# Half-array score products in the attention, and the first expert begun block by block, in a four-layer kernel on one Trainium2 core

## The chip, the core and the metric

The program runs on one NeuronCore of a Trainium2 chip. The metric is the device time of one execution in microseconds (us); before the change the median of three runs is 1733.72 us (1733.39 to 1739.96). TensorE (PE) multiplies matrices into the accumulation banks `ps`, VectorE (DVE) and ScalarE (ACT) read and write those banks and the on-chip memory, GpSimd (POOL) works on the on-chip memory alone, SyncE (SP) starts transfers.

## What is computed

One sequence of 2048 tokens with 128 features passes through four residual layers, all in float32 by the reference:

```python
x = x + _L0_attn_ref(_layernorm(x), ...)     # delta-rule memory, 16 heads of 8, chunks of 128
x = x + _L0_ffn_ref(_layernorm(x), ...)      # 8 experts, the best 2 of a softmax gate, SwiGLU 128->256->128
x = x + _L1_attn_ref(_layernorm(x), ...)     # softmax attention, 16 query heads of 64, one shared key and value head
x = x + _L1_ffn_ref(_layernorm(x), ...)      # 128->512->128, relu
```

The second attention is the large part:

```python
q = (x @ Wq + bq).reshape(B, S, H, DK)
k = x @ Wk + bk
v = x @ Wv + bv
scores = jnp.einsum('bshd,btd->bhst', q, k) / np.sqrt(DK)
w = jax.nn.softmax(scores, axis=-1)
out = jnp.einsum('bhst,btd->bshd', w, v).reshape(B, S, H * DV)
```

and the gate of the experts:

```python
scores = jax.nn.softmax(x @ gate_w.T, axis=-1)
top_scores, sel = jax.lax.top_k(scores, K)       # K = 2 of 8
```

## The kernel before, in words

Each engine has a program of its own, written out by hand; semaphores tie them together. What an engine does next is therefore fixed: an instruction that waits holds up all that stands behind it on the same engine. Tokens are handled in `NB` = 4 blocks of 512 (`BT`).

**The experts** (`two_experts`, line 1275, on PE). After the first layer's output is added to `x` (DVE, line 907), DVE takes the statistics of each block (752, 758, 761), POOL the inverse root (412), DVE normalises (771), PE transposes (1129), ACT copies to `xnT` (574) and to the 16-bit `xhigh` (614), POOL forms the rest `xlow` (487). PE then forms the gate logits (1254) for all blocks. All eight experts are computed for all tokens. For each expert PE forms eight pieces (`n` = 0 to 7, two halves of the hidden size for each block), each with six 16-bit products of 512 columns (1270 to 1272), ACT applies silu (624), DVE multiplies (953), and after two pieces PE projects down (1263) and DVE adds the block with its gate weight `gatew` (945). Between the logits and the first line 953 DVE works out `gatew`: softmax (919 to 924), then the rank of each expert by comparing all pairs of experts, 128 x 1024 elements an operation (927 to 932), then 933 and 936. POOL splits each expert's weights into a 16-bit value and rest (474, 477, 480) when they have landed; SP loads them, the first two after `x_added` of all blocks. PE starts the experts when `xlow` of all four blocks is there.

**The attention** (`attention`, 64 heads of 512 queries: 4 blocks by 16 query heads, called c). For each head PE forms the transposed scores in 8 steps j, each of two key tiles (256 keys by 512 queries) in two banks; ACT exponentiates a step (`pr`, line 648); POOL adds the steps up (seven adds, line 524, and one fold, 529) for the denominators; PE multiplies with the values (`weigh_values`, 1377, four key tiles in a call). For float16 products to be exact enough, key and query are each split in a high and a low part of 64 rows; `khl` holds the key's high part over its low part, `qhh` the query's high part twice. One product over 128 rows (1325, 1339) thus gives high times high plus low times high. The term high times low comes from `kh1` (POOL's copy of the high key part, lines 491 and 502) and `qlm`. The row maximum has to be subtracted from the scores. In even steps it is the 65th row of `qlm` against a constant row of `kh1` (1329); in odd steps ACT writes it into the banks first (658) from `minus_max`, PE adds 1339 and then 1350 and 1351, which use the upper and the lower 64 rows of the array for the two key tiles. The maxima themselves come from approximate scores: `max_pair` (1364) makes two products, one in each half of the array's rows, DVE reduces them (985), eight times a head and one to two heads ahead; DVE joins them (993), SP stores them (355), loads them again as `minus_max` (357) and as the row of `qlm` (358).

In each quarter of a head PE's order is: an even score step, an odd one, `max_pair`, `weigh_values`, `max_pair`. Once a head come the denominators (1384), once in two heads the next queries (1411), once in eight heads the projection of the group (1397, 1405). The loop over blocks of queries is a hardware loop of three turns of 16 heads, with 8 heads ahead of it and 8 behind.

ACT may exponentiate step j of a head only when POOL has added step j of the head before (`exp_step` waits for `pool_acc`): PE and ACT can run up to about one head ahead of POOL, not more. PE's `denominators` of a head waits for POOL's fold of it.

## Time and profile before

| | |
|---|---|
| median of 3 runs | 1733.72 us (1733.39 to 1739.96) |
| the profiled execution, its own time | 1724.46 us |
| its span, first to last instruction | 1722.7 us |
| PE busy | 1602.0 us (93%) |
| POOL busy | 1337.7 us (78%) |
| DVE busy | 1127.7 us (65%) |
| ACT busy | 959.1 us (56%) |
| mean granted clock of TensorE | 0.976 |

The profiled execution lies 9.3 us below the median of the runs. Busy shares are means over stages: up to about 247 us the program is in the first layer, to about 423 us in the experts, to about 1678 us in the attention, and then in the last layer. A matmul is shown longer than its place in the pipeline: what counts is the distance between the starts of successive ones.

### The profile page before, as it was taken

What the parts mean: (1) busy time and instruction counts of PE and PEld (TensorE: products, weight loads), DVE (VectorE), ACT (ScalarE), POOL (GpSimd) and SP (SyncE); (2) the same over time, 40 slices, a digit from 0 to 9 for tenths busy, and PEclk for the clock granted to TensorE, in tenths of its full rate; (3) what the DMA queues carried; (4) which work ended last, traced back from release to release, by engine and by line L of the source; (5) the groups of instructions that cost most, each with busy time, mean ns of one, the idle gap of its engine ahead of it and who ended that gap; (6) DMA issues with size and microseconds to landing.
All of it is one profiled execution on the core that took longest, in us unless ns stands there. A gap on an engine that the chain in (4) does not pass through costs nothing.

```text
span 1722.7 us, 28927 instructions
## 1 busy us (share of the span) xinstructions
PE 1602.0 (93%) x9896; PEld 690.3 (40%) x9896; DVE 1127.7 (65%) x1604; ACT 959.1 (56%) x1155; POOL 1337.7 (78%) x701
## 2 busy tenths in 40 slices
PE   3899988999799999999999999999999999999988
PEld 2798875666322222332232223223222322323336
DVE  6996565557666667666755776676677577677612
ACT  4000103333477776676666766676666676678752
POOL 5895223211499999999988998998899899899990
PEclk8999997999799999999999999999999999999999
DMA  2111101000100121112112111210210121111100
GB/s 79 37 24 29 40 21 28 20 18 11 24 13 13 16 41 16 17 14 38 14 16 39 16 16 13 41 13 13 40 16 13 15 42 17 13 24 27 16 4 25
DMA packets 60896, 40.16 MB, mean 23 GB/s; under 512 B 28720, under 2 KB 55888, under 8 KB 60752
## 3 DMA queue, kind: packets, MB, share of 16 engines
q1 hardware_dynamic: 60320, 38.10, 12.3%
q8 instruction: 81, 1.33, 0.4%
q14 instruction: 63, 0.52, 0.2%
q10 hardware_dynamic: 432, 0.21, 0.1%
HBM read 25.26 MB, written 4.37 MB: 17 GB/s over the span
## 4 chain that ended last, share of the span: by engine, by line
PE 64%; DVE 16%; issue 8%; DMA 6%; POOL 3%; ACT 3%; DVEq 0%; SPq 0%; POOLq 0%; ACTq 0%
PE ps L1377 20%; PE ps L1364 6%; DVE cmax L985 5%; PE ps L1325 4%; PE ps L1339 4%; PE ps L1263 3%; PE ps L1329 3%; DMA minus_max<-maxima 3%; DMA maxima<-m 3%; PE ps L1350 2%; POOL acc L524 2%; PE ps L1214 2%; PE ps L1156 2%; DVE osum L1006 2%; PE ps L1411 2%
## 5 line engine op out<-in xcount | busy, mean ns | idle before, releaser
L524 POOL TENSOR_TENSOR acc<-acc,pr 128x1024 f32<-128x1024 f32 x382 | 908.5, 2378 | 67.7 <-ACT pr L648 34.0
L985 DVE TENSOR_REDUCE cmax<-ps 128x1 f32<-128x1024 f32 x512 | 626.4, 1224 | 318.2 <-PE ps L1364 313.7
L648 ACT ACTIVATE pr<-ps 128x1024 f32<-128x1024 f32 x512 | 497.8, 1021 | 274.2 <-PE ps L1329 265.1
L1377 PE MATMUL ps<-pr,vt 128*64 128x512 f32 x2048 | 495.9, 604 | 11.5 <-DVE osum L1006 8.5
L658 ACT ACTIVATE ps<-minus_max 128x1024 f32<-128x1024 f16 x256 | 263.2, 1028 | 86.1 <-DMA minus_max<-maxima 79.4
L1364 PE MATMUL ps<-khh,qhh 64*128 64x512 f16 x1024 | 205.3, 397 | 35.8 <-DVE cmax L985 33.6
L1377 PEld LDWEIGHTS ps<-pr,vt 128*64 128x64 f32 x2048 | 129.3, 136 | 262.6 <-issue 223.3
L1325 PE MATMUL ps<-qhh,khl 128*128 128x512 f16 x512 | 198.0, 387 | 4.8 <-issue 4.8
L1329 PE MATMUL ps<-qlm,kh 65*128 65x512 f16 x512 | 196.0, 383 | 0.0
L524 POOL TENSOR_TENSOR acc<-pr 128x1024 f32<-128x1024 f32 x64 | 150.6, 2353 | 8.7 <-ACT pr L648 8.7
L1339 PE MATMUL ps<-qhh,khl 128*128 128x512 f16 x512 | 154.0, 382 | 3.5 <-ACT ps L658 3.0
L1364 PEld LDWEIGHTS ps<-khh,qhh 64*128 64x128 f16 x1024 | 58.8, 109 | 221.8 <-DVE cmax L985 159.4
L1351 PE MATMUL ps<-qlow,khigh 64*128 64x512 f16 x256 | 99.6, 389 | 0.0
L1350 PE MATMUL ps<-qlm,kh 64*128 64x512 f16 x256 | 99.5, 389 | 0.0
L624 ACT ACTIVATE act<-ps 128x512 f32<-128x512 f32 x64 | 38.2, 597 | 101.9 <-PE ps L1272 90.1
L1325 PEld LDWEIGHTS ps<-qhh,khl 128*128 128x128 f16 x512 | 50.0, 98 | 95.7 <-issue 64.1
L474 POOL TENSOR_TENSOR ew<-ew,wscale 128x512 f32<-128x512 f32 x8 | 8.5, 1057 | 100.2 <-DMA ew<-in_ew 100.2
L529 POOL TENSOR_TENSOR acc<-acc 128x512 f32<-128x512 f32 x63 | 80.3, 1274 | 4.9
L1339 PEld LDWEIGHTS ps<-qhh,khl 128*128 128x128 f16 x512 | 48.7, 98 | 70.8 <-ACT ps L658 13.8
L463 POOL TENSOR_TENSOR amat<-amat,eye 128x256 f32<-128x256 f32 x32 | 23.2, 725 | 68.4 <-DVE amat L873 68.4
L446 POOL TENSOR_TENSOR qprod<-ukk,qdots 128x1024 f32<-128x1024 f32 (+7 forms) x44 | 63.1, 1461 | 14.1 <-DVE qdots L847 14.1
L412 POOL TENSOR_TENSOR rstd<-var,minus_half 128x4 f32<-128x4 f32 x16 | 16.5, 1033 | 66.6 <-DVE var L761 66.5
(181 smaller groups left out, 1965.8 us busy)
## 6 DMA issues: line engine op xcount, KB each, us to landing
minus_max<-maxima SPq DMA_DIRECT2D x64, 128.0 KB, 3.9
share<-inverses SPq DMA_DIRECT2D x14, 512.0 KB, 5.9
qhh<-qhh SPq DMA_DIRECT2D x64, 64.0 KB, 1.9
qlow<-qlm SPq DMA_DIRECT2D x64, 64.0 KB, 1.9
scratch<-ukk SPq DMA_DIRECT2D x32, 96.0 KB, 1.9
sub<-scratch SPq DMA_DIRECT2D x64, 48.0 KB, 1.8
ew<-in_ew SPq DMA_DIRECT2D x24, 128.0 KB, 2.2
x<-in_x SPq DMA_DIRECT2D x4, 256.0 KB, 5.6
```

The source lines that it names most:

```text
L524: nc.gpsimd.tensor_tensor(acc[:, c % 2, :, :], first, pr[:, j, :, :], ALU.add).then_inc(pool_acc, 1)
L529: nc.gpsimd.tensor_tensor(acc[:, c % 2, 0, :], acc[:, c % 2, 0, :], acc[:, c % 2, 1, :], ALU.add).then_inc(folded, 1)
L648: nc.scalar.activation(pr[:, j, :, :], ps[:, 2 * (j % 2):2 * (j % 2) + 2, :], ACT.Exp).then_inc(p_ready, 1)
L658: nc.scalar.activation(ps[:, 2:4, :], minus_max[:, c % 2, :].unsqueeze(1).broadcast_to([P, 2, BT]), ACT.Copy, scale=MSPLIT).then_inc(place ...
L985: V.tensor_reduce(cmax[:, c % 2, i // 2, i % 2:i % 2 + 1], ps[:, at:at + 2, :].rearrange("p b c -> p (b c)"), AX.X, ALU.max).then_inc(mx_f ...
L1325: mm(bank(a), khl[:, keys], qhh[:, slot, :], start=True, stop=False)
L1329: last = mm(bank(a), kh1[:, keys], qlm[:, slot, :], start=False, stop=True)
L1339: mm(bank(2 + a), khl[:, keys], qhh[:, c % RING, :], start=False, stop=False, skip_group_check=True)
L1350: mm(bank(2), kh1[0:DK, keys[0]], qlm[0:DK, slot, :], start=False, stop=True, skip_group_check=True)
L1351: mm(bank(3), khigh[DK:2 * DK, keys[1]], qlow[DK:2 * DK, slot, :], start=False, stop=True, skip_group_check=True).then_inc(st_ready, 1)
L1364: last = mm(bank(at + a), qhh[half, c % RING, :].rearrange("d (p t) -> d t p", t=TPB)[:, i // 2, :], khh[half, m * BT:(m + 1) * BT], start ...
L1377: last = mm(ps[DK * a:DK * (a + 1), OB, :], vt[:, t, :], pr[:, t // 2, a, :], start=(t < 2), stop=(t >= KT - 2))
```

## The change

**All score products in half arrays.** `kh1`, `qlm` and `khigh` are gone. A second key array `klh` holds the low part over the high part; SP makes it from `khl` with eight transfers of half a block each (before: four, to `khigh`). `half_products` makes one product for the even key tile in the upper 64 rows of the array and one for the odd key tile in the lower 64 rows. An even step is now high x high, low x high, high x low and a fourth pair that subtracts the maximum: 64 equal rows of the constant `ones16` (1.0) against the 64 rows of `minus_max`. An odd step is the first three of these pairs onto ACT's maximum. The transfer of the maximum's row into `qlm` is gone; the even step of j = 0 waits for `low_doubled` and for `minus_in` in place of `ql_ready` and `max_in`.

**Expert 0 begun block by block.** PE transposes two blocks, begins expert 0, and takes blocks 2 and 3, and the gate logits, between its pieces. SP loads the first experts and POOL splits them before the second normalisation, not after it. DVE's gate arithmetic stands between lines 953 of expert 0, and finds the best two by two maxima over 128 x 128 elements in place of the ranks; expert 0's additions come later, in expert 1.

The diff, cut:

```diff
@@ sync @@
-            sp.wait_ge(x_added, NB)
+            sp.wait_ge(qo_sbuf, SUB)
...
                 sp.dma_start(minus_max[:, c % 2, :], maxima[0, :].partition_broadcast(P)).then_inc(minus_in[c % 2], 16)
-                sp.dma_start(qlm[DK:DK + 1, c % RING, :], maxima).then_inc(max_in[c % 2], 16)
...
-            for b in range(NB):
+            def swap_keys(b, half):
                 cols = slice(BT * b, BT * (b + 1))
-                sp.wait_ge(kh_ready, b + 1)
-                sp.dma_start(khigh[DK:2 * DK, cols], khl[0:DK, cols]).then_inc(khigh_in, 16)
+                sp.wait_ge((kh_ready, kl_ready)[half], b + 1)
+                sp.dma_start(klh[DK * (1 - half):DK * (2 - half), cols],
+                             khl[DK * half:DK * (half + 1), cols]).then_inc(keys_swapped, 16)
@@ gpsimd @@
-            for b in range(NB):
-                rsqrt_rows(2, b)
...
             split_expert(0, 0, 0, True)
+            split_expert(1, 1, 0, True)
+            rsqrt_rows(2, 0)
             for b in range(NB):
+                if b < NB - 1:
+                    rsqrt_rows(2, b + 1)
                 pool.wait_ge(xhigh_ready, b + 1)
...
-            split_expert(1, 1, 0, True)
             pool.wait_ge(ew_split, 2)
-            nc.gpsimd.memset(kh1[DK:DK + 1, :], MSPLIT).then_inc(klm_ones, 1)
...
-            for b in range(NB):
-                pool.wait_ge(kh_ready, b + 1)
-                cols = slice(BT * b, BT * (b + 1))
-                nc.gpsimd.tensor_copy(kh1[0:DK, cols], khl[0:DK, cols]).then_inc(klm_ones, 1)
@@ scalar @@
+            save_block(0)
+            save_block(1)
+            silu(0, 0)
+            save_block(2)
+            silu(0, 1)
+            silu(0, 2)
+            silu(0, 3)
+            save_block(3)
+            silu(0, 4)
+            silu(0, 5)
             act.wait_ge(w_in, W_REST)
             act.wait_ge(shift_ready, 1)
             nc.scalar.activation(probs[:, :, :], probs[:, :, :], ACT.Exp).then_inc(gate_exp, 1)
-            with act.Fori(0, EXPERTS) as e:
+            silu(0, 6)
+            silu(0, 7)
+            with act.Fori(1, EXPERTS) as e:
@@ vector @@
+            def first_of(places, values):
+                step(V.tensor_reduce(r1[:, :], values, AX.X, ALU.max))
+                step(V.tensor_tensor(pick[:, :, :], values, over_e(r1[:, :]), ALU.is_equal))
+                step(V.tensor_tensor(pick[:, :, :], pick[:, :, :], falling, ALU.mult))
+                step(V.tensor_reduce(r1[:, :], pick[:, :, :], AX.X, ALU.max))
+                step(V.tensor_tensor(places, pick[:, :, :], over_e(r1[:, :]), ALU.is_equal))
...
-            V.tensor_tensor(cmp_gt[:, :, :, :], other, own, ALU.is_gt)
-            step(V.tensor_tensor(cmp_eq[:, :, :, :], other, own, ALU.is_equal))
...
-            step(V.tensor_reduce(rank[:, :, :], cmp_gt[:, :, :, :], AX.X, ALU.add))
...
@@ tensor @@
+                    if n == 1:
+                        transpose_xn(2, 2, 6)
+                    if n == 3:
+                        transpose_xn(2, 3, 7)
+                    if n == 5:
+                        gates()
...
+            def half_products(at, c, j, keys, queries, first=False, last=False, placed=False):
+                for a, cols in enumerate(key_tiles(j)):
+                    half = slice(DK * a, DK * (a + 1))
+                    done = mm(bank(at + a), keys[a][half, cols], queries[half, c % RING, :], start=first, stop=last,
+                              skip_group_check=placed)
+                return done
+
+            k_high, k_low = (khl, klh), (klh, khl)
+
             def scores(turn, c, j):
...
-                for a, keys in enumerate(key_tiles(j)):
-                    mm(bank(a), khl[:, keys], qhh[:, slot, :], start=True, stop=False)
-                    if j == 0 and a == 0:
-                        pe.wait_ge(ql_ready, turn * HEADS + c + 1)
-                        pe.wait_ge(max_in[c % 2], turn * (8 * HEADS) + 16 * (c // 2 + 1))
-                    last = mm(bank(a), kh1[:, keys], qlm[:, slot, :], start=False, stop=True)
+                half_products(0, c, j, k_high, qhh, first=True)
+                half_products(0, c, j, k_low, qhh)
+                if j == 0:
+                    pe.wait_ge(low_doubled[c % 2], turn * (8 * HEADS) + 16 * (c // 2 + 1))
+                half_products(0, c, j, k_high, qlow)
+                if j == 0:
+                    pe.wait_ge(minus_in[c % 2], turn * (8 * HEADS) + 16 * (c // 2 + 1))
+                for a in range(2):
+                    half = slice(DK * a, DK * (a + 1))
+                    last = mm(bank(a), ones16[half, :], minus_max[half, c % 2, :], start=False, stop=True)
                 last.then_inc(st_ready, 1)
...
-                    mm(bank(2 + a), khl[:, keys], qhh[:, c % RING, :], start=False, stop=False, skip_group_check=True)
+                half_products(2, c, j, k_high, qhh, placed=True)
+                half_products(2, c, j, k_low, qhh, placed=True)
```

The order of PE in one quarter of a head, before (the last two rows are the products with the values and `max_pair`):

```order
L1364 MATMUL ps<-khh,qhh 128x512 x2
L1325 MATMUL ps<-qhh,khl 128x512
L1329 MATMUL ps<-qlm,kh 128x512
L1325 MATMUL ps<-qhh,khl 128x512
L1329 MATMUL ps<-qlm,kh 128x512
L1339 MATMUL ps<-qhh,khl 128x512 x2
L1350 MATMUL ps<-qlm,kh 128x512
L1351 MATMUL ps<-qlow,khigh 128x512
L1364 MATMUL ps<-khh,qhh 128x512 x2
L1377 MATMUL ps<-pr,vt 64x512 x4
```

and with the change (1389 is `half_products`, 1411 the maximum, 1435 `max_pair`, 1448 the values):

```order
L1435 MATMUL ps<-khh,qhh 128x512 x2
L1389 MATMUL ps<-qhh,khl 128x512
L1389 MATMUL ps<-qhh,klh 128x512 x2
L1389 MATMUL ps<-qhh,khl 128x512
L1389 MATMUL ps<-qlow,khl 128x512
L1389 MATMUL ps<-qlow,klh 128x512
L1411 MATMUL ps<-minus_max,ones 128x512 x2
...
L1435 MATMUL ps<-khh,qhh 128x512 x2
L1448 MATMUL ps<-pr,vt 64x512 x4
```

The eight score products of a quarter have become fourteen (the row of "..." leaves out the six of the odd step), in seven pairs that follow each other and the `max_pair` on either side without a product over the full array between them.

The order of DVE around the gate, with the change (934 is what 953 was, 945 is expert 0's addition):

```order
L934 TENSOR_TENSOR hidT<-ps,act 128x512 x5
L975 TENSOR_REDUCE r<-ps 128x16
L976 TENSOR_TENSOR probs<-ps,r 128x128
L934 TENSOR_TENSOR hidT<-ps,act 128x512
L979 TENSOR_REDUCE r<-probs 128x16
...
L934 TENSOR_TENSOR hidT<-ps,act 128x512
L984 SCALAR_TENSOR_TENSOR rest<-first,probs 128x128
...
L987 SCALAR_TENSOR_TENSOR gatew<-probs,pick 128x128
L945 SCALAR_TENSOR_TENSOR x<-ps,gatew,x 128x128 x4
```

Six of expert 0's eight line 953 now stand ahead of the gate's arithmetic; eight small operations stand between the seventh and the eighth, and eight more ahead of the first addition.

## Rows read from the trace of the kernel before

**Rows 1.** The page: the span, and busy time of each engine.

```profile
span 1722.7 us, 28927 instructions
PE 1602.0 (93%) x9896; PEld 690.3 (40%) x9896; DVE 1127.7 (65%) x1604; ACT 959.1 (56%) x1155; POOL 1337.7 (78%) x701
```

**Rows 2.** Timeline of PE, one quarter of a head: start, us, what, [idle before <-releaser].

```profile
1002.59 0.41 PE L1364 MATMUL ps<-khh,qhh 64*128 64x512 f16 x2
1002.93 0.39 PE L1325 MATMUL ps<-qhh,khl 128*128 128x512 f16 x1
...
1003.81 0.59 PE L1339 MATMUL ps<-qhh,khl 128*128 128x512 f16 x2
1004.34 0.39 PE L1350 MATMUL ps<-qlm,kh 64*128 64x512 f16 x1
...
1004.57 0.38 PE L1364 MATMUL ps<-khh,qhh 64*128 64x512 f16 x2
1004.88 1.94 PE L1377 MATMUL ps<-pr,vt 128*64 128x512 f32 x8
1006.75 0.41 PE L1364 MATMUL ps<-khh,qhh 64*128 64x512 f16 x2
```

**Rows 3.** Timeline of PE's weight loads at the same place.

```profile
1004.35 0.11 PEld L1364 LDWEIGHTS ps<-khh,qhh 64*128 64x128 f16 x2
```

**Rows 4.** Timeline of POOL: first add of heads 0, 4, 5, 19 and 63, then the last adds.

```profile
459.42 2.36 POOL L524 TENSOR_TENSOR acc<-pr 128x1024 f32<-128x1024 f32 x1 [4.51 <-ACT pr L648]
...
534.96 2.37 POOL L524 TENSOR_TENSOR acc<-pr 128x1024 f32<-128x1024 f32 x1
...
553.64 2.35 POOL L524 TENSOR_TENSOR acc<-pr 128x1024 f32<-128x1024 f32 x1
...
812.11 2.35 POOL L524 TENSOR_TENSOR acc<-pr 128x1024 f32<-128x1024 f32 x1
...
1665.47 2.35 POOL L524 TENSOR_TENSOR acc<-pr 128x1024 f32<-128x1024 f32 x1
1667.96 9.82 POOL L524 TENSOR_TENSOR acc<-acc,pr 128x1024 f32<-128x1024 f32 x4
```

**Rows 5.** POOL's waits in 475 to 1672 us: in total, times, longest.

```profile
POOL acc L524 <- ACT pr L648: 37.1, 29, 2.9
```

**Rows 6.** PE's longest wait in the same stretch.

```profile
PE ps L1364 <- DVE cmax L985: 24.3, 28, 1.2
```

**Rows 7.** The chain of waits where the loop over query blocks turns, and behind it.

```profile
904.56 2.34 issue
...
920.14 3.13 DMA maxima<-m
923.28 3.87 DMA minus_max<-maxima
```

**Rows 8.** The chain of waits from the second normalisation into the experts.

```profile
264.35 3.23 PE ps L1254 x16
267.60 0.30 DVE r L919
...
354.14 0.39 PE ps L1270
...
372.00 0.39 PE ps L1270
```

**Rows 9.** Timeline of all engines at the start of the experts.

```profile
257.64 0.66 PE L1129 MATMUL ps<-ident,xn 128*128 128x128 f32 x4 [2.48 <-DVE xn L771]
...
269.47 0.61 PE L1270 MATMUL ps<-xhigh,whigh 128*128 128x512 f16 x1 [1.90 <-POOL xlow L487]
...
269.92 1.28 ACT L624 ACT_TABLE_LOAD   x1
...
271.71 2.13 DVE L927 TENSOR_TENSOR cmp_gt<-probs 128x1024 f32<-128x1024 f32 x1
...
279.65 1.29 DVE L953 TENSOR_TENSOR hidT<-ps,act 128x512 f32<-128x512 f32 x2 [0.32 <-DVE gatew L936]
```

More of the change, by code:

```diff
@@ L210, in build @@
         q_doubled = [sem(f"q_doubled{b}") for b in range(2)]
-        max_in = [sem(f"max_in{b}") for b in range(2)]
         minus_in = [sem(f"minus_in{b}") for b in range(2)]
@@ L402, in _ @@
             nc.gpsimd.memset(minus_half[:, :], -0.5)
-            step(nc.gpsimd.memset(earlier[:, :, :], 1.0))
-            nc.gpsimd.affine_select(out=earlier[:, :, :], in_=earlier[:, :, :], compare_op=ALU.is_gt, fill=0.0, base=0,
-                                    pattern=[[1, EXPERTS], [-1, EXPERTS]],
-                                    channel_multiplier=0).then_inc(consts, 1)
+            nc.gpsimd.memset(ones16[:, :], MSPLIT / DK)
+            for e in range(EXPERTS):
+                last = nc.gpsimd.memset(desc[:, e:e + 1], float(EXPERTS - e))
+            last.then_inc(consts, 1)
             def rsqrt_rows(k, b):
@@ L903, in _, with add_projection @@
             add_outputs(NRG - 1, SLOTS - 1)
-            for b in range(NB):
+            def add_projection(b):
                 dve.wait_ge(proj_psum, b + 1)
@@ L908, in _, with hidden, add_expert @@
                                 ALU.add).then_inc(x_added, 1)
+            def hidden(e, n):
+                dve.wait_ge(gt_psum, e * UP + n + 1)
+                dve.wait_ge(act1_ready, e * UP + n + 1 + FREE["act1_ready"])
+                V.tensor_tensor(hidT[:, (n // 2) % 2, n % 2, :], ps[:, 2 * (n % 2) + 1, :], act1[:, n % 2, :],
+                                ALU.mult).then_inc(hid_ready, 1)
+            def add_expert(e, b, first=False):
+                n = e * NB + b
+                src = DOWN0[b] if first else 4 + b % 2
+                dve.wait_ge(down_psum, n + 1)
+                dve.wait_ge(down_added, n + FREE["down_added"])
+                for t in range(TPB):
+                    i = TPB * b + t
+                    last = V.scalar_tensor_tensor(x[:, i, :], ps[:, src, t * P:(t + 1) * P],
+                                                  gatew[:, i, bass.ds(e, 1)], x[:, i, :], ALU.mult, ALU.add)
+                last.then_inc(down_added, 1)
@@ new lines, in _ @@
+            hidden(0, 7)
+            step(V.scalar_tensor_tensor(rest[:, :, :], first[:, :, :], -2.0, probs[:, :, :], ALU.mult, ALU.add))
+            first_of(pick[:, :, :], rest[:, :, :])
+            step(V.tensor_tensor(pick[:, :, :], pick[:, :, :], first[:, :, :], ALU.add))
+            step(V.scalar_tensor_tensor(gatew[:, :, :], probs[:, :, :], 1.0 / WSCALE, pick[:, :, :], ALU.mult,
+                                        ALU.mult))
+            add_expert(0, 0, True)
+            for n in range(UP):
+                hidden(1, n)
+                if n < 3:
+                    add_expert(0, n + 1, True)
+                if n in (3, 4):
+                    add_expert(1, n - 3)
+                if n >= 6:
+                    add_expert(1, n - 4)
@@ L1294, in _, with expert_up, first_expert @@
-            two_experts(0, first=True)
-            with pe.Fori(1, EXPERTS // 2) as ep:
-                two_experts(ep)
+            def expert_up(e, n, s):
+                b, j = n // 2, n % 2
+                pe.wait_ge(act1_ready, e * UP + n - 1 + FREE["act1_ready"])
+                project(bank(2 * j), s, 0, j, b).then_inc(up_psum, 1)
+                pe.wait_ge(hid_ready, e * UP + n - 1 + FREE["hid_ready"])
+                project(bank(2 * j + 1), s, 1, j, b).then_inc(gt_psum, 1)
+            def first_expert():
+                transpose_xn(2, 0, 4)
+                transpose_xn(2, 1, 5)
+                pe.wait_ge(ew_in[0], 48)
+                pe.wait_ge(ew_split, 1)
+                for n in range(UP):
+                    if n % 2 == 0:
+                        pe.wait_ge(xlow_ready, n // 2 + 1)
+                    expert_up(0, n, 0)
+                    if n == 1:
[4 more added lines that the diff above has]
+                        gates()
+                    if n % 2 == 0 and n > 0:
+                        expert_down(0, n // 2 - 1, 0, True)
@@ new lines, in one_expert @@
+            def one_expert(e, turn, s, second=False):
+                pe.wait_ge(ew_in[s], turn * 48 + 48)
+                pe.wait_ge(ew_split, e + 1)
+                for n in range(UP):
+                    expert_up(e, n, s)
+                    if n % 2 == 0 and n > 0:
+                        expert_down(e, n // 2 - 1, s)
+                    elif n == 0:
+                        expert_down(e - 1, NB - 1, 1 - s, second)
+            first_expert()
+            one_expert(1, 0, 1, True)
```

143 lines of the change are left out of this document (59 added, 84 removed).

## The prediction

> **What bounds the kernel now.** I read the page first, then the order of time of single engines, then the chain of waits. PE is busy 93% of the span and POOL 78% [rows 1], but POOL hardly works outside the attention, so its share has to be read there. POOL's first add of head 0 starts at 459.42, that of head 63 at 1665.47 [rows 4]: 63 heads in 1206.05 us, 19.14 each. Heads 4 to 5 take 18.68 with no wait shown: that is POOL's own pace, seven adds of 2.36 with a gap behind each, and the fold. Over the first 19 heads (459.42 to 812.11) the mean is 18.56, the first of them with a wait of the start; over the other 44 it is 19.39 [rows 4]. So the attention has two limits close together: POOL at about 18.6 us a head in the first third, something slower after it. POOL waits for ACT's exponentials 37.1 us in all [rows 5]. ACT itself mostly waits for PE, and PE's only large wait is 24.3 us for DVE's maxima [rows 6]. PE is what is slower after head 19.
>
> PE's work in a quarter of a head repeats every 4.16 us (1002.59 to 1006.75) [rows 2]. Four full-array products start 0.22 apart (1002.93 to 1003.81). From `max_pair` in half arrays to the first full product it is 0.34 instead, and from the second line 1339 to the pair 1350/1351 it is 0.32 (1003.81 + 0.21 to 1004.34). From that pair to the next pair of halves it is 0.23 again [rows 2]. So each change between the full array and half arrays costs about 0.11.
>
> **The attention, part by part.** *Steps of the array.* An even step was four full products and is now four pairs; an odd step was two full products and a pair, and is now three pairs. In steps of 0.22 that is seven before and seven after: the number of matmuls grows, the steps don't, if a pair costs 0.22. Rows 2 show such a distance once in a quarter, never seven in a row. Bounds: 0.21 (512 columns at the distance of the two lines 1339) and 0.34 (the dearest step beside them); I take 0.22, the nearest row. What goes is the two changes of array use between `max_pair` and the scores and inside the odd step: 2 x 0.11 = 0.23 a quarter, 0.92 a head, 59 us over 64 heads on PE. The changes around `weigh_values` stay.
>
> *How much arrives.* Only what PE loses against POOL. With 0.92 less, PE's mean pace over the last 44 heads would be 18.47, just below POOL's 18.6. PE and ACT may run nearly a head ahead of POOL, so the dear heads (group projection, loop turn) are paid from that lead, and POOL becomes the limit throughout. After the change, 63 heads take 63 x 18.6, plus 1.0 at the first head, plus 0.9 because in the last turn POOL also has root and shift of three blocks: 1173.7. Gain: 1206.05 - 1173.7 = 32.4 us. It fits under the 37.1 that POOL waits for ACT [rows 5]. Behind the attention nothing moves: POOL's last adds end at 1677.78 [rows 4], and the last layer follows them as before.
>
> *Waits.* The even step of j = 0 now waits for `minus_max`. SP started the row of `qlm` behind that transfer on the same queue, so the old wait was no earlier. The stretch from maximum to landing is 3.13 + 3.87 = 7.0 us [rows 7], begun half a head (9.3 at POOL's pace) ahead of its use, with DVE's last reduction before it; ACT's odd step needs the same data. I cost this at nothing; the cover is PE's work of two quarters, now 0.46 shorter, and if it is gone each head loses that 0.46 again. SP has one transfer less a head and eight for the keys instead of four, all but the last two ahead of the first maximum; those two are needed only from j = 4. POOL loses four copies and a memset that nothing waits for. At the start POOL's constants change by a few small memsets: 0, within 0.3.
>
> **The experts.** Now PE starts the first expert product at 269.47 [rows 9], but DVE is in the gate's arithmetic from 267.60 [rows 8] until its first line 953 at 279.65 [rows 9], with operations over 1024 elements such as 2.13 for one; PE gets two pieces done and stops. From there an expert takes 17.86 (354.14 to 372.00) [rows 8], bound by PE, which the change leaves.
>
> With the change, PE starts expert 0 right behind the transposes of block 1, which before begin at 257.64 and take 0.66 [rows 9]: about 258.3. Block 0's `xlow` is there, since POOL has split both experts during the recurrence. Six products at the distance of 0.43 that 269.47 and after show at half clock give 2.6, so 260.9; DVE now normalises each block ahead of the next one's statistics and has block 3's still to do, 1.7 taken, between 0 and 3. The first line 953 starts at about 262.6: 17.0 earlier. What comes back onto the path: two groups of transposes, 1.3; the gate's 16 products (32 records), of which 16 records take 3.23 [rows 8] at half clock, so 3.5 at full and 6.5 at half: 3.5 taken, since PE is then dense. The gate's arithmetic is now sixteen small operations behind the exponential, 0.33 apart as 919 and 920 are [rows 8], in two parts of 2.6 each, and two table loads of 1.28 on ACT [rows 9]: 7.8 in all, of which PE's lead of two pieces hides some; 3.7 taken, between 0 and 9. Gain: 17.0 - 1.3 - 3.5 - 3.7 = 8.5, between 0 and 12.5. The keys and the first heads follow the experts as before, so it stays.
>
> **Sum.** 32.4 + 8.5 = 40.9. Against the profiled execution's own 1724.46 that is 1683.6; the runs' median lies 9.3 higher, and I forecast there: 1733.7 - 40.9 = **1692.8 us**. About 0.5% (9 us) is what a measurement of this kernel can tell from no change.
>
> **The rivals.**
> *A, the forecast: POOL becomes the limit* (0.60), with 1683 to 1702 of its own.
>
> *B, PE's saving is partly eaten* (0.15). DVE and the maximum's transfers stand in the same circle as PE. At the loop's turn PE has 2.34 without work and the chain then runs through 7.0 of transfers [rows 7], which no cheaper product shortens; a shorter quarter also exposes more of DVE's reductions [rows 6]. If the lead never builds up, half of the attention's gain is left and the experts give 5: 16 + 5 = 21, 1713. For it: at that turn PE loses more than three heads' saving at once. Against: in the first third POOL already was the limit, with PE 0.92 dearer.
>
> *C, POOL is faster than 18.6* (0.11). Its adds last 2.36, and the gaps behind them may shrink when all data waits for it. Then PE's whole 59 comes, less what PE waits: 50 to 59 and 8.5, 1666 to 1675. Against: heads 4 to 5 had data ready and show 18.68.
>
> *D, slower: pairs that don't hide their weight loads* (0.08). Each pair of half arrays needs two new weight loads of about 0.11. In rows 3 those of line 1364 start at 1004.35, while the pair 1350/1351 that began at 1004.34 still runs, so once at least the load is hidden. If in a row of seven the next pair can load only when the one before has gone, each costs 0.33: 7 x 0.11 - 0.23 = +0.54 a quarter, 2.2 a head. Then 44 heads at 21.6 and 19 at about 20 are +95 + 27, less 8.5: about 1847. It decides from a pair of 0.25 upwards (0.23 / 7 = 0.033 more), where PE gains nothing. The Trainium skill, page "TensorE: Matmul & The Clock Gate", section "The mechanism", speaks for this rival: it says that a weight load overlaps matmuls in flight only when its row group differs, and here the next pair has the row groups of the pair before. By that rule the time is this rival's; the load of line 1364 [rows 3], in the same row groups, starts beside the pair in flight and speaks against it.
>
> *E, no change* (0.06): a pair of 0.25 in a row, attention the same, experts 0 to 8.5: 1725 to 1734. That the change doesn't do what it says is part of this: the order of PE shows the pairs adjacent, so they can only fail by their price.
>
> **How the numbers follow.** The range has to hold A, most of B and the better part of C: 1673 to 1715. Left out are D, E and the tails of B and C, about 0.2. Faster by over 0.5%: A, B and C, 0.86; within: E, 0.06; slower: D, 0.08.
>
> **What would show it.** PE's quarter of a head: 3.93 between the starts of `max_pair` where it was 4.16, with pairs 0.22 apart; 4.16 or more means E or D. POOL's heads: 18.6 to 18.7 throughout, also across the loop's turn, with waits for ACT of under 8 us in all; 19 with waits left means B. PE then waits for POOL or ACT over a microsecond a head. `minus_max` should not appear as what PE waits for at the even step. In the experts: first line 1318 at about 258, first attention add 8 earlier than 459.4. The forecast is wrong if POOL is not at its pace, or if its pace depends on what DVE and ACT do beside it, for DVE and POOL are both busier per microsecond then.

## The result and the profile after

The changed kernel takes 1716.85 us (median of 4 runs, 1714.35 to 1722.54) beside 1736.84 for the one before: a ratio of 0.9876, 95% interval 0.9849 to 0.9902. It is faster by some 20 us, where 40.9 were forecast, and 1716.85 lies above the range. The profiled execution took 1714.35 us, only 10 under the profiled one of before, which lay below its own median. In a later call the same kernel took 1701.57 (e15), ratio 0.9826 (0.9807 to 0.9846). Both are results; the runs below narrow down what lies between them and don't settle it.

The page of the changed kernel, span and busy times (against [rows 1]):

```profile
span 1712.6 us, 31797 instructions
PE 1551.2 (91%) x11432; PEld 700.0 (41%) x11432; DVE 1106.5 (65%) x1610; ACT 950.9 (56%) x1149; POOL 1334.2 (78%) x703
```

PE is busy 51 us less. Its timeline over one quarter of a head (against [rows 2]), and its weight loads there (against [rows 3]):

```profile
1003.03 0.41 PE L1435 MATMUL ps<-khh,qhh 64*128 64x512 f16 x2
1003.27 0.38 PE L1389 MATMUL ps<-qhh,khl 64*128 64x512 f16 x1
...
1003.49 0.38 PE L1389 MATMUL ps<-qhh,khl 64*128 64x512 f16 x1
1003.70 0.38 PE L1389 MATMUL ps<-qlow,khl 64*128 64x512 f16 x1
...
1003.92 0.38 PE L1411 MATMUL ps<-minus_max,ones 64*128 64x512 f16 x2
...
1004.78 0.38 PE L1435 MATMUL ps<-khh,qhh 64*128 64x512 f16 x2
...
1007.35 0.41 PE L1435 MATMUL ps<-khh,qhh 64*128 64x512 f16 x2
...
1011.28 0.41 PE L1435 MATMUL ps<-khh,qhh 64*128 64x512 f16 x2
```

```profile
1003.28 0.09 PEld L1389 LDWEIGHTS ps<-qhh,khl 64*128 64x128 f16 x1
1003.49 0.09 PEld L1389 LDWEIGHTS ps<-qlow,khl 64*128 64x128 f16 x1
```

Read the starts: pairs follow each other at 0.21 to 0.22, also seven in a row (1003.27 to 1004.78 is 1.51 for seven steps), and the load of the next pair starts while the pair before is in flight. A quarter without a wait is 3.93 (1007.35 to 1011.28). PE's work got as much shorter as was forecast.

POOL's first adds of head 0 and of head 63 (against [rows 4]):

```profile
454.55 2.35 POOL L529 TENSOR_TENSOR acc<-pr 128x1024 f32<-128x1024 f32 x1 [4.28 <-ACT pr L669]
...
1655.83 2.36 POOL L529 TENSOR_TENSOR acc<-pr 128x1024 f32<-128x1024 f32 x1
```

63 heads take 1201.28 us, 19.07 each, where 1173.7 in all was forecast: 4.8 less than in the profile before. So PE is cheaper and a head is on average hardly shorter.

The average hides how the heads differ. From one first add of POOL to the next, 39 of the 63 heads take at most 18.8 us in either profile, which is POOL's own pace. What the average has above that pace stands in few heads: 18 of over 19 us before, 21 after. In these POOL stands still, for instance behind the projection of a group of heads (3.70 us of PE), before and after:

```profile
884.50 4.79 POOL L524 TENSOR_TENSOR acc<-acc,pr 128x1024 f32<-128x1024 f32 x2 [2.75 <-ACT pr L648]
```

```profile
882.40 4.80 POOL L529 TENSOR_TENSOR acc<-acc,pr 128x1024 f32<-128x1024 f32 x2 [2.75 <-ACT pr L669]
```

By the forecast a lead of PE and ACT over POOL covers such a wait; here it didn't. What holds PE and ACT back is in the waits of 460 to 1665 us: in total, times, longest (against [rows 5, 6]):

```profile
ACT ps L679 <- DMA minus_max<-maxima: 122.5, 56, 3.0
...
POOL acc L529 <- ACT pr L669: 29.7, 23, 2.7
PEld ps L1411 <- DMA minus_max<-maxima: 27.5, 36, 1.4
PE ps L1389 <- ACT ps L679: 25.2, 41, 0.7
PE ps L1435 <- DVE cmax L1032: 23.9, 46, 1.5
...
PE ps L1411 <- DMA minus_max<-maxima: 10.7, 20, 1.0
```

In the same stretch before, ACT waited 75.0 us for `minus_max`, also 56 times, and PE for ACT's maximum only 3.0. The wait of POOL for ACT fell from 37.1 only to 29.7. One such wait, in the timeline of all engines:

```profile
1009.15 0.16 DVE L1040 TENSOR_REDUCE m<-cmax 128x4 f16<-128x8 f32 x1
1009.34 0.32 SPq L355 DMA_DIRECT2D maxima<-m  x1
...
1012.80 0.32 SPq L357 DMA_DIRECT2D minus_max<-maxima  x1
...
1017.02 1.03 ACT L679 ACTIVATE ps<-minus_max 128x1024 f32<-128x1024 f16 x1 [2.41 <-DMA minus_max<-maxima]
...
1017.04 0.39 PE L1411 MATMUL ps<-minus_max,ones 64*128 64x512 f16 x2 [0.41 <-DMA minus_max<-maxima]
...
1018.10 0.39 PE L1389 MATMUL ps<-qhh,khl 64*128 64x512 f16 x1 [0.67 <-ACT ps L679]
```

From the maximum (1009.15) to its landing are 7.87 us; ACT had been idle for 2.41, PE for 0.41. ACT then needs 1.03 to place it, and PE stands a second time, 0.67. The chain of work that ended last, on the page of the profile, says the same of the whole: PE 47%, DVE 22%, DMA 19%, where it was PE 64%, DVE 16%, DMA 6% before.

The start of the experts (against [rows 8, 9]):

```profile
260.92 0.63 PE L1318 MATMUL ps<-xhigh,whigh 128*128 128x512 f16 x1
...
262.48 2.02 DVE L792 TENSOR_SCALAR xn<-x,moments,rstd 128x128 f32<-128x128 f32 x4 [0.53 <-POOL rstd L422]
262.50 1.15 POOL L498 TENSOR_TENSOR xlow<-xnT,xhigh 128x512 f16<-128x512 f32 x1
...
265.81 0.69 DVE L934 TENSOR_TENSOR hidT<-ps,act 128x512 f32<-128x512 f32 x1
...
277.68 3.63 PE L1298 MATMUL ps<-gate,xnT 128*128 128x8 f32 x32
...
282.05 1.28 ACT L641 ACT_TABLE_LOAD   x1 [4.22 <-DVE probs L976]
...
283.67 1.28 ACT L626 ACT_TABLE_LOAD   x1
```

The first line 934 comes at 265.81, 13.8 before the old 279.65, where 17.0 was forecast; 1.4 of the difference is the unchanged first layer ahead of it, which ended that much later in this execution. Deep in the experts the same piece is 4.93 earlier than before (332.18 for 337.11), some 6 against its own stage start.

### The profile page after: what moved, and what is told of

Read it like the earlier page. It is cut to its first block, busy times and chain, and to the rows that moved or that the text cites. A ratio compares the mean times of both kernels' runs of the same rounds, so it can differ in the third digit from the quotient of the medians.

```text
span 1712.6 us, 31797 instructions
## 1 busy us (share of the span) xinstructions
PE 1551.2 (91%) x11432; PEld 700.0 (41%) x11432; DVE 1106.5 (65%) x1610; ACT 950.9 (56%) x1149; POOL 1334.2 (78%) x703
## 4 chain that ended last, share of the span: by engine, by line
PE 47%; DVE 22%; DMA 19%; issue 6%; ACT 4%; POOL 1%; DVEq 0%; SPq 0%; ACTq 0%; POOLq 0%
PE ps L1448 14%; DMA minus_max<-maxima 11%; DVE cmax L1032 10%; DMA maxima<-m 8%; PE ps L1389 5%; PE ps L1435 4%; PE ps L1311 3%; DVE qlow L1045 3%; ACT ps L679 3%; DVE osum L1053 2%; PE ps L1261 2%; PE ps L1203 2%; PE ps L1482 2%; PE ps L1468 1%; PE ps L1318 1%
## 5 line engine op out<-in xcount | busy, mean ns | idle before, releaser
L1448 PE MATMUL ps<-pr,vt 128*64 128x512 f32 x2048 | 495.9, 604 | 22.8 <-DVE osum L1053 15.4
L1389 PE MATMUL ps<-qhh,khl 64*128 64x512 f16 x1024 | 307.4, 378 | 31.4 <-ACT ps L679 25.2
L1389 PE MATMUL ps<-qhh,klh 64*128 64x512 f16 x1024 | 303.2, 378 | 0.0
L1389 PE MATMUL ps<-qlow,klh 64*128 64x512 f16 x512 | 193.5, 378 | 0.0
L1389 PE MATMUL ps<-qlow,khl 64*128 64x512 f16 x512 | 193.5, 378 | 0.0
L1389 PEld LDWEIGHTS ps<-qhh,khl 64*128 64x128 f16 x1024 | 97.0, 99 | 77.3 <-ACT ps L679 42.9
L1389 PEld LDWEIGHTS ps<-qhh,klh 64*128 64x128 f16 x1024 | 96.9, 99 | 53.8 <-issue 0.8
L1411 PE MATMUL ps<-minus_max,ones 64*128 64x512 f16 x512 | 98.2, 379 | 11.2 <-DMA minus_max<-maxima 10.7
L1389 PEld LDWEIGHTS ps<-qlow,khl 64*128 64x128 f16 x512 | 48.3, 94 | 60.5 <-issue 1.0
```

The source lines that it names most:

```text
L1389: done = mm(bank(at + a), keys[a][half, cols], queries[half, c % RING, :], start=first, stop=last, skip_group_check=placed)
L1411: last = mm(bank(a), ones16[half, :], minus_max[half, c % 2, :], start=False, stop=True)
L1448: last = mm(ps[DK * a:DK * (a + 1), OB, :], vt[:, t, :], pr[:, t // 2, a, :], start=(t < 2), stop=(t >= KT - 2))
```

## The experiments

"Before" is the kernel before on the same chip in the same call; "a head" is the mean of 63 between POOL's first adds.

**e1, e2: the parts alone.** e1 is before with `scores` and `klh` of the change, e2 before with `two_experts` and the gate of the change:

```diff
-                    mm(bank(a), khl[:, keys], qhh[:, slot, :], start=True, stop=False)
+                half_products(0, c, j, k_high, qhh, first=True)
...
```

```diff
+                    if n == 1:
+                        transpose_xn(2, 2, 6)
...
```

> The kernel before with the half-array score products alone; the expert stage as before. Theory 1 (a circle bounds the heads: last maxima on DVE, two transfers of 7 to 8 us, ACT's placing, PE's scores, back to the maxima): the cheaper quarter of PE only makes PE and ACT wait longer for minus_max; attention 5 to 15 us shorter, time 0.992 to 0.997 of before. Rival (POOL and PE share the limit as forecast): attention 30 us shorter, 0.982.

> The kernel before with expert 0 begun block by block alone; attention as before. Both theories: the experts end 5 to 8 us earlier and nothing behind them changes: 0.995 to 0.997. If much more than that is missing or added, the two halves of the change act on each other.

e1: 1715.62, ratio 0.9902 (0.9879 to 0.9925), a head 18.90, ACT still waits 107.8 for `minus_max`. The attention is 15.4 us shorter in the profiles, so e1 lies between the two theories, near the first. e2: 1727.88, 0.9965 (0.995 to 0.998), as expected. The two savings add up to 25 us: both parts help, and the attention's 19 against 32.4 is what falls short most.

**e3, e4: the circle cut.** The circle is the ring of waits through the row maximum: PE's products for the maxima, DVE's reductions, the two transfers, ACT's placing, and PE's next scores, behind which come the next products for the maxima. Here a constant tile stands in for the maximum, in the change and in before, and the landing of the true one is waited for a quarter of a head later:

```diff
-                if j == 1:
+                if j == 3:
...
-                    last = mm(bank(a), ones16[half, :], minus_max[half, c % 2, :], start=False, stop=True)
+                    last = mm(bank(a), ones16[half, :], fixed[half, :], start=False, stop=True)
```

> The changed kernel with the circle cut: what is subtracted from the scores is a constant tile, the same size, in ACT's placing and in PE's even steps. The maxima are still computed, stored and loaded with the same transfers, but only waited for one quarter of a head later, by ACT before its second placing of a head. Leaves out the right maximum. Theory 1: POOL's pace of 18.6 a head throughout, attention about 1175 us instead of 1201, time 0.970 to 0.975 of before, POOL waiting for ACT under 12 us. Rival (POOL, with PE's dear heads, bounds already): within 3 us of the changed kernel, 0.987.

> The kernel before with the same cut: constant tile in ACT's placing, a constant row in qlm, the row's transfer left out, minus_max waited for a quarter later. Leaves out the right maximum. Theory 1: what is left is PE's work of 4.16 a quarter and the dear heads; attention 5 to 20 us shorter than before, 0.988 to 0.996, and the difference from the changed kernel with the same cut is most of the 32 us forecast. Rival: 0.999, no change, since the transfers were hidden.

e3: 1696.1, 0.9784 (0.9763 to 0.9805), a gain of 38 us; the ratio expected was 0.970 to 0.975. A head is 18.67, POOL waits for ACT 6.8 in all, and now ACT waits for POOL:

```profile
ACT pr L671 <- POOL acc L531: 79.0, 75, 1.7
...
POOL acc L531 <- ACT pr L671: 6.8, 3, 4.2
```

That is the state the forecast described, 3 us from its time. The wait of 2.75 behind the group's projection is gone, and 6 heads of over 19 us are left: with the circle cut, PE and ACT have their lead. e4: 1708.57, 0.9857 (0.9836 to 0.9879), a head 18.82. I expected less of it (0.988 to 0.996) and missed: the circle already cost before some 26 us. What looked like PE's pace in the profile before was to a good part this. I missed a second time: e4 and e3 were to differ by most of the 32 us, and the 63 heads differ by 9.0 (1185.32 and 1176.32). Without the circle, PE's cheaper quarter is worth no more than that ahead of POOL's pace.

**e7, e8: neither circle nor POOL.** As e3 and e4, with POOL's adds on half the columns:

```diff
-                    nc.gpsimd.tensor_tensor(acc[:, c % 2, :, :], first, pr[:, j, :, :],
+                    nc.gpsimd.tensor_tensor(acc[:, c % 2, 0, :], first, pr[:, j, 0, :],
```

> The changed kernel with the circle cut as in e3, and POOL's adds on half the columns (128 x 512), so that neither bounds. Leaves out the right maximum and half of the denominators' terms. What is left is PE with DVE and ACT beside it. If PE's quarter of 3.93 is worth what it was forecast at, this is 45 to 59 us below e8: about 0.945 of before.

> The same two cuts in the kernel before. PE's quarter of 4.16 is left: a plain head of 17.5, 0.972 to 0.98 of before. If e7 and e8 are equal, PE's saving is eaten by DVE or ACT before POOL or the circle come into it.

e7: 1646.47, 0.9487 (0.9465 to 0.9509). e8: 1684.25, 0.9708 (0.9685 to 0.9731). They differ by 37.8, some 31 without the experts' 6.5, and by 35.8 over the 63 heads of the profiles, against the 59 that PE's 0.92 a head is. My 45 to 59 missed, and e8 lies just under its 0.972 to 0.98. In the chain of work that ended last DVE has 20% in e7 and 11% in e8, PE 74% and 82%. DVE may be what takes the rest, which no run isolates: its share of the chain grows, but the wait of PE's weight loads for DVE's maxima, 180.8 us in e7, is 180.7 in the changed kernel too.

**e6, e11: the circle lengthened** by one more transfer, in the change and in before:

```diff
+                sp.dma_start(maxima, maxima0).then_inc(max_hop, 16)
+                sp.wait_ge(max_hop, turn * (16 * HEADS) + 16 * (c + 1))
```

> The changed kernel with one more transfer in the circle, a copy of the maxima from one place in device memory to another, about 2 us a head. Theory 1: the circle was at POOL's pace or above, so nearly all of it shows: 60 to 120 us more than the changed kernel, 1.025 to 1.06 of before. Rival (transfers hidden): under 10 us more.

> The kernel before with the same extra transfer in the maximum's circle as e6. e6 gave +95 us on the changed kernel (64 heads, some 1.5 us each). Theory 1 (the maximum's circle binds before the change as well, as e4 suggests, with 26 us to win): +70 to +95 us, ratio 1.04 to 1.055. Theory 2 (before the change there is cover for about a microsecond, because the even steps take the maximum as a row and PE is slower): +20 to +60 us, 1.012 to 1.035. Theory 3 (the transfer is hidden before): under +10 us.

e6: 1812.03, 1.0449 (1.0426 to 1.0472). e11: 1817.21, 1.0477 (1.0426 to 1.0527). Both are as the first theory expected. The hop takes 2.7, but `minus_max` then lands in 2.9 instead of 4.3 or 3.9: 1.3 to 1.7 net. A head grew by 1.59 and 1.48. A microsecond more in the circle is thus about a microsecond a head, in both kernels. It is no exact price: the mean granted clock was 0.964 and 0.966 in these two, against 0.980 and 0.976 without the hop, and no run separates PE's slower stretches from the wait itself.

**e5, e14, e9: the circle begun earlier.** All product pairs of the maxima go one place earlier on PE and on DVE:

```diff
                 if after:
-                    pair_max(turn, c + 1, 4)
                     pair_max(turn, c + 1, 5)
                 if c > 0:
                     add_output(turn, c - 1)
...
```

> The changed kernel with the eight max_pair of the coming heads one place earlier on PE and DVE, so that a head's last maxima are formed ahead of the first products with the values and not behind them; nothing is left out. One more max_pair stands ahead of head 0 (1 to 2 us at the start). Theory 1 (circle): the circle begins up to 2 us earlier in heads without low queries, half of that in the others, and of the 20 us that cutting it gave most comes: 0.978 to 0.983 of before. Rival (what counts is how long a transfer takes beside others, or DVE): as the changed kernel, 0.987 to 0.990.

Slower, where 0.978 to 0.983 was expected: 1755.51, 1.0123 (1.0101 to 1.0144). The wait for `minus_max` fell to 19.1 as meant, and two others took its place:

```profile
DVE osum L1053 <- ACT osum L685: 130.8, 60, 3.0
PE ps L1436 <- DVE cmax L1032: 118.7, 119, 1.5
```

DVE's `add_output` waits for ACT's copy of the head before; with one pair less ahead of it, it stood there, the reductions behind it were late, and PE had no free bank. e14 puts two pairs ahead of it again, e9 also moves the low queries behind the last reduction:

```diff
                     pair_max(turn, c + 1, 5)
+                    pair_max(turn, c + 1, 6)
                 if c > 0:
                     add_output(turn, c - 1)
-                if after:
-                    pair_max(turn, c + 1, 6)
...
```

> e5 with one thing altered: DVE's wait for ACT's copy (add_output) behind the pairs 5 and 6, the low queries ahead of the last reduction as in the changed kernel. It tells which half of e9's edit paid. Theory 1 (the place of add_output alone): 1697 to 1708 us, ratio 0.978 to 0.984, DVE's wait for ACT under 30 us. Theory 2 (both are needed; the low queries between pairs hold PE's banks): DVE's wait for ACT falls, but PE's wait for the maxima stays over 60 us and the ratio is 0.99 to 1.01.

> The changed kernel with every product pair of the maxima one place earlier on PE and DVE, as in e5, but DVE now waits for ACT's copy of the head before (add_output) only behind its pairs 5 and 6, and the two low-query operations stand behind the last reduction of the maximum. Theory 1 (e5 lost because DVE's wait for ACT's copy came with one pair less ahead of it, so that PE had no free bank for its pairs; the maximum's circle itself was shortened): the wait of DVE for ACT falls from 129 to under 30 us, PE's wait for the maxima's banks from 117 to under 30, minus_max stays a small wait (under 30 for ACT), and the time is 1697 to 1710, a ratio of 0.978 to 0.985. Theory 2 (any earlier pair costs PE a bank it needs, whatever DVE's order): PE's wait for the maxima stays above 80 us and the time stays at or above that of before, 1.00 to 1.012. Theory 3 (the place of the low-query operations matters more: PE's third pair of a head waits for them): a wait for low_doubled or qlow of over 20 us, 0.99 to 1.00.

e14: 1696.48 (before 1722.77, 0.9848, 0.982 to 0.9877). e9: 1698.71 (before 1732.11, 0.9791, 0.9752 to 0.9831), a head 18.67. DVE's wait for ACT is back at 6.4 in both. Both times are within 1 us of what the first theories expected; that ACT would wait under 30 us for `minus_max` missed in e9, where it is 55.9. The waits of e14, 460 to 1665 us:

```profile
ACT ps L679 <- DMA minus_max<-maxima: 16.3, 9, 2.9
POOL acc L529 <- ACT pr L669: 7.3, 2, 6.2
```

e14 differs from e5 only in the place of `add_output` among DVE's pairs, so that alone decided it. Nothing is left out in e14 or e9, and there POOL is the limit as forecast: 18.71 and 18.67 a head, with POOL waiting 7.3 and 8.8 us for ACT.

**e10, e13, e12: the order of SP.** In e10 only DVE's last reduction goes ahead of the low queries:

```diff
+                    pair_max(turn, c + 1, 7)
+                    row_max(turn, c + 1)
                 if c % 2 == 0 and after > 1:
                     low_query(turn, c + 2)
                     low_query(turn, c + 3)
...
```

> The changed kernel with only DVE's order altered: the last reduction of the maximum ahead of the two low-query operations of every second head, not behind them. Theory 1 (the circle of the maximum binds: what stands in it ahead of the transfers is paid): in every second head the maximum leaves 0.5 to 1.5 us earlier, which gives at most half of that a head: 5 to 20 us less than the changed kernel, ratio 0.977 to 0.985 against before, and less waiting of ACT for minus_max (128 now). Theory 2 (the circle's start is PE's seventh pair and not DVE's order): within 3 us of the changed kernel, 0.986 to 0.990. Rival: the low-query result comes too late for the third pair of a quarter and a new wait takes back what is won, 0.99 or more.

1780.37, 1.0259 (1.021 to 1.0308), where 5 to 20 us less than the changed kernel was expected: the largest miss. DVE and SP in one second head of e10:

```profile
1025.18 0.16 DVE L1040 TENSOR_REDUCE m<-cmax 128x4 f16<-128x8 f32 x1
1025.30 1.53 DVE L1045 SCALAR_TENSOR_TENSOR qlow<-ps,bq,qhh 64x512 f16<-64x512 f32 x2
```

```profile
1026.07 1.76 SPq L338 DMA_DIRECT2D qlow<-qlow  x2
1027.87 0.68 SPq L355 DMA_DIRECT2D maxima<-m  x1
```

The maximum is there at 1025.34, but SP's queue has the low queries' transfers ahead of its store, and these now come after it: the store starts 2.5 later. e13 gives SP the same order, e12 does so on e9:

```diff
+                if follow(turn, c):
+                    store_max(turn, c + 1)
                 if c % 2 == 0 and follow(turn, c) > 1:
                     double_low(turn, c + 2)
                     double_low(turn, c + 3)
                 if follow(turn, c):
-                    place_max(turn, c + 1)
+                    load_max(turn, c + 1)
```

> e10 with the same order of SP. Theory 1 (e10 lost because SP's queue kept the low queries ahead of the store of the maximum, and the low queries came later by the last pair, its wait for PE and the reduction; the maximum therefore left later, not earlier): the loss of e10 turns into a gain, 1700 to 1715 us, ratio 0.979 to 0.988. Theory 2 (e10 lost because the low queries' bank came free later, or because PE's queries came late): it stays at 1760 to 1785, 1.015 to 1.03, with the waits for minus_max much reduced but another wait grown.

> e9 with SP's order matched to DVE's: SP stores the maximum, issues the two transfers of the low queries while the store is on its way, and then loads minus_max. In e9 SP still waited for the low queries ahead of the store, 1.6 us after the maximum was there, in every second head. Theory 1 (that wait of SP stands in the circle and e9 still loses by it): ACT's wait for minus_max falls from 56 to under 25 us and the time is 2 to 10 us under e9, ratio 0.973 to 0.978. Theory 2 (in e9 POOL is already the limit, 18.67 a head against 18.6): within 3 us of e9, 0.977 to 0.981.

e13: 1707.34, 0.9912 (0.9884 to 0.9941). SP's order is its only edit against e10, and it is 73 us under it, or some 60 by the two ratios, since before took 1732.11 beside e10 and 1722.77 beside e13. Its time is in the expected 1700 to 1715, its ratio is not. e12: 1697.91 (0.9867, 0.9838 to 0.9897), within 1 us of e9, though ACT's wait for `minus_max` fell from 55.9 to 14.9: with POOL the limit, this is worth nothing. Its ratio missed both expectations for the same reason as e13's.

These two calls were on one chip, and the kernel before took 1728.04 to 1742.28 in the first and 1717.51 to 1724.93 in the second. So its time moves between calls, not only between chips. The kernels that POOL bounds hardly moved: e3, e9, e12, e14 and e16 have medians of 1696.1 to 1698.71 in four calls on three chips.

**e15, e16: change and best order on one chip,** five rounds. e15 is the changed kernel and has no edit; e16 is e14's.

> The changed kernel itself, beside e16 and the kernel before on one chip, since the kernel before took 1722.8 us beside e12 to e14 and 1732 to 1737 beside the others. Theory 1 (the kernel before varies from chip to chip by about 0.7%, the changed one by less): the changed kernel takes 1712 to 1720 whatever before takes, so that its ratio lies between 0.988 and 0.997. Theory 2 (all kernels move together): the ratio is 0.985 to 0.990 at whatever level.

> e14 beside the changed kernel on the same chip. Theory 1 (the order of DVE closes the circle; e14 gains what e3 gained by cutting it, about 20 us): 14 to 22 us under e15. Theory 2 (the lower time of e14 was the chip's): under 8 us below e15.

e15: 1701.57 (1699.09 to 1704.28). e16: 1697.05 (1691.13 to 1699.46), 0.9792 (0.9769 to 0.9815). Before: 1731.84. e15 missed both of its theories: the changed kernel itself is 15 us faster here. e16 is 4.5 under it, in the range of its second theory, but not for that theory's reason: e14's kernel took the same on both chips (1696.48 and 1697.05), and the changed kernel is what moved. What goes with it is in the DMA issues (KB each, median us to landing), first of the first measurement, then of e15:

```profile
minus_max<-maxima SPq DMA_DIRECT2D x63, 128.0 KB, 4.3
...
maxima<-m SPq DMA_DIRECT2D x63, 1.0 KB, 3.2
```

```profile
minus_max<-maxima SPq DMA_DIRECT2D x63, 128.0 KB, 4.2
...
maxima<-m SPq DMA_DIRECT2D x63, 1.0 KB, 2.9
```

The two transfers take 7.1 instead of 7.5, and a head 18.78 instead of 19.07: 18 us over 63 heads. e1, with the same attention, lies between them with 7.2 and 18.90. The attention of before doesn't follow so closely: 6.8 and 19.14 in the first measurement, 7.3 and 19.19 in e2. That the landing times are the cause is therefore likely for the changed kernel and not shown. What remained of the wait for `minus_max` in e15 is 100.9 us, of which little reaches POOL, since POOL waits 15.8 us for ACT.

## Why the prediction was wrong

*Steps of the array:* right. Pairs of 0.22 in a row, a quarter of 3.93; the rows of PE show it.

*Rival D:* false, and so is E. The Trainium skill, page "TensorE: Matmul & The Clock Gate", section "The mechanism", has it that a weight load overlaps matmuls in flight only when its row group differs. The trace does not agree: loads into the row groups of the pair in flight start at 1003.28 and 1003.49 beside it, and the pairs keep their 0.22. The same section also lets a load go ahead into a background weight buffer; the trace fits that, though no row names the buffer.

*Waits:* this step failed. "I cost this at nothing", with the price of a failure put at 0.46 a head. The stretch from the last reduction to the landing was compared with a distance of half a head, but it is a circle: PE's pairs give DVE its reductions, these give the maximum, the two transfers give ACT its placing, and without it PE can't go on to the next pairs. I read 7.0 us of it [rows 7] and no wait of ACT for `minus_max`, which stood at 75 us in the trace before. With PE's part shorter, the rest is uncovered: 122.5 us of waiting. e3 shows the size: without the circle the change is at 1696.1, some 20 us under the first measurement (16 by the ratios) and 5 under e15, and 3.3 from the sum.

*What bounds the kernel now:* half wrong as well. "PE is what is slower after head 19" was read from a mean of 19.39 over 44 heads, and 21 of these 44 took at most 18.8. In the others more than half of the price was the circle's, which kept PE from its lead: e4 takes the circle away and leaves PE, and wins 26 us. So PE's 0.92 was never the price of each of those heads.

*How much arrives:* 32.4 was forecast, the profiles show 4.8 in the first measurement and 22.7 in e15 (1206.05 less 1183.38), both against a profile of before that lay below its median. POOL's pace as a bound holds: 18.67 a head in e3, e9 and e16, 1176 us for 63 heads against the forecast 1173.7. That it comes so close is in part luck: the three heads with POOL's root and shift take 20.3 to 20.6 each in e3, some 5.6 more than three at 18.6 where 0.9 was taken, and 22 heads of under 18.4 largely make up for it. And of the 29.7 us that e3 wins over the heads of before, 20.7 come with the circle (e4) and 9.0 with PE, where the forecast gave all to PE.

*The experts:* 8.5 forecast, 6 measured (e2: 0.9965; the trace of the change: 6 against its stage start). The gate's products came out as taken, 3.6 for 3.5. Mis-sized was DVE's normalising: 1.94 and 2.02 for the two blocks ahead of the first line 934, beside POOL's `xlow`, where before it took 1.11 without, and so that line is about 2 later than worked out. "So it stays" isn't sure either: POOL's first add, 459.42 before, came at 454.55 in the first measurement, at 457.80 in e2 and at 460.52 in e15 (the last section has the clock of that stage).

*The rivals:* it was B, with the circle I named and gave a chance of 0.15. "If the lead never builds up" is in the main what happened. Its mechanism was right, but held to the loop's turn, and ACT waited for the circle's data 56 times. One argument for it was misread: 2.34 us without work at that turn are 2.5 heads' saving of 0.92, not more than three. Its 1713 is 4 from the first measurement, in part by luck: e15 took 1701.57, which lies in the stated range and even in A's 1683 to 1702, with B's mechanism still there: 18.78 a head, ACT 100.9 us at `minus_max`, POOL waiting 15.8 where A said under 8. The forecast A came about only in e3, e9, e12, e14 and e16. The check that the prediction set, "19 with waits left means B", reads the trace correctly, and that `minus_max` should not hold PE at the even step failed, with 10.7 us in 20 waits.

## What to carry to other kernels

Before an engine's saving is counted, write out the circle that passes through it and add up the whole: reductions, transfers, placing, queue positions. Then look for waits on the circle's data anywhere, also on engines that seem to have slack; one of 75 us was there to be read, and a cut like e4's prices it before the change is built. Read the heads or turns of a loop one by one before a mean of them is put down to one engine: here most were at POOL's pace already, and a saving on PE could arrive only in the others.

Where one engine's order is changed, every in-order queue that serves it has to be changed with it: the same edit was worth 60 to 73 us more with SP's order matched (e10, e13), and one wait with a pair too few ahead of it turned a gain into 20 us of loss (e5). And one call's time of such a kernel isn't its time in the next: the intervals of two calls of the changed kernel, 0.9849 to 0.9902 and 0.9807 to 0.9846, don't touch.

## What the runs showed of the hardware

**Landing times vary.** A store of 1 KB from 128 partitions took 2.9 to 3.3 us as a median, the load of 128 KB from one row 3.9 to 4.3; single transfers of the first measurement took 2.8 to 4.8 and 3.2 to 4.9. In it and in e15 the medians stay within 0.2 from one quarter of the run to the next; between runs they differ. The load behind a copy within the main memory took 2.9. A transfer of 64 KB within the on-chip memory took 1.9, less than the 1 KB into the main memory, so size isn't what is paid. The Trainium skill, page "DMA: Bandwidth & Descriptors", section "Anatomy of one DMA — SWDGE (gpsimd) path", puts most of the fixed time of a transfer that GpSimd issues into the confirmation that the last byte has landed; the transfers here are issued by SP, and no run here separates that part.

**DVE beside POOL.** DVE's normalising of a block took 1.11 alone and 1.94 to 2.02 when POOL's `xlow` (1.15) ran beside it. In e10 an operation with two operands in the on-chip memory took 2.77 beside POOL's adds; in the changed kernel one took 0.68, started at 1010.67, about where one of POOL's adds ended and the next began. The row of e10:

```profile
1007.45 2.77 DVE L1073 TENSOR_TENSOR osum<-share,osum 128x512 f32<-128x512 f32 x1
```

The Trainium skill, page "SBUF — State Buffer", section "Who interferes with whom", says that these two engines share a pair of ports as an exclusive lock; the surcharge of up to 0.9 beside 1.15 of POOL and of 2.1 beside adds of 2.36 fits that.

**The clock in the key stage.** Windows of 5 us in the first measurement, then in e15: start and end, length, PE busy, weight loads, DVE, ACT, POOL, PE's clock, DMA share, GB/s.

```profile
430.00:435.00 5.00, 2.16 (x8) 0.56 (x8) 4.43 (x6) 1.86 (x4) 1.26 (x1) 1.00 0.00 0
435.00:440.00 5.00, 2.23 (x8) 0.48 (x8) 4.94 (x6) 0.00 (x0) 0.00 (x0) 0.52 0.32 75
```

```profile
430.00:435.00 5.00, 5.00 (x23) 4.15 (x21) 0.83 (x1) 1.26 (x2) 0.00 (x0) 0.50 0.00 0
```

The granted clock fell to the lower level (0.50, that is 1.2 GHz) at about 428 in e15 and at about 435 in the first measurement, in the same code, after stretches in which PE waited for ACT and DVE. The first head came at 460.52 in e15 and at 454.55 there; of the 6.0 between them 2.5 stood already at the end of the experts. I take the earlier fall for the rest, some 3.5 us; no run isolates it.
